# The indirect stores of routed rows in a decoder layer with 64 experts: four under way at a time in place of three

## The diff under test

A constant goes from 3 to 4. It sets how many stores earlier the one is that GpSimd waits for before it issues the next, and how many of a batch's last stores the readers of `xs` and the writers of the row buffers wait for. The number of stores, their data and their order stay; the gathers of the results at the end keep their own constant of 3.

```diff
@@ -44,7 +44,7 @@
 ROWS_AT, WEIGH_GAP, COMBINE_AT = 20, 6, 88
 HIDDEN_AT, ADD_AT, DENSE_AT = 76, 72, 86
 GROUPS = E // 4
-SENT_AHEAD, GOT_AHEAD = 3, 3
+SENT_AHEAD, GOT_AHEAD = 4, 3
 UP_AT = 4
 CROSS_AT = 64640
 XPV_AT = CROSS_AT + 88192
```

## The computation

```python
# x (16, 128, 256), ctx (16, 128, 256): 16 sequences of 128 tokens, one decoder layer
x = x + self_attention(layernorm(x))        # 32 heads of 8; compressed, selected and window branches
x = x + cross_attention(layernorm(x), ctx)  # 8 heads

def _moe_forward(hidden_states, ...):       # on layernorm(x): T = 2048 rows, E = 64 experts, K = 8
    shared_out = jax.nn.silu(x @ shared_gate_w) * (x @ shared_up_w) @ shared_down_w
    router_logits = x @ gate_w
    probs = jax.nn.softmax(router_logits.astype(jnp.float32), axis=-1)
    topk_w, topk_idx = lax.top_k(probs, K)
    topk_w = topk_w / jnp.sum(topk_w, axis=-1, keepdims=True)
    combine = jnp.zeros((T, E), dtype=x.dtype).at[jnp.arange(T)[:, None], topk_idx].add(topk_w)
    def body(acc, ws):
        gw, uw, dw, c = ws
        hdn = jax.nn.silu(x @ gw) * (x @ uw)
        return (acc + c[:, None] * (hdn @ dw), None)
    expert_out, _ = lax.scan(body, jnp.zeros_like(x), (expert_gate_w, expert_up_w, expert_down_w, combine.T))
    out = expert_out + jax.nn.sigmoid(x @ shared_expert_gate_w) * shared_out
```

## The kernel as it stood

| | before |
|---|---|
| time, median of 3 runs | 935.54 us (931.46 to 937.35) |
| profiled execution, its own time | 934.05 us |
| its span | 932.2 us |
| granted TensorE clock, mean | 0.943 |
| TensorE busy | 831.4 us (89%) |
| VectorE busy | 654.3 us (70%) |
| ScalarE busy | 536.7 us (58%) |
| GpSimd busy | 565.8 us (61%) |
| DMA, mean over the span | 149 GB/s |

### Its profile

One profiled execution on the slowest core, in us unless ns is written; L12 is line 12 of the kernel. 1 busy time (PEld: TensorE's weight loads), 2 busy tenths in 40 slices (PEclk: granted clock), 3 DMA queues, 4 the chain that ended last, 5 costly groups with the idle time before them and its releaser, 6 DMA issues.

```text
span 932.2 us, 21352 instructions
## 1 busy us (share of the span) xinstructions
PE 831.4 (89%) x6381; PEld 654.9 (70%) x6381; DVE 654.3 (70%) x1972; ACT 536.7 (58%) x1381; POOL 565.8 (61%) x752
## 2 busy tenths in 40 slices
PE   5987999999999999987878788636999999999898
PEld 3766777777777777755556555425899989998555
DVE  6856777878778778687777777651555676666765
ACT  2433766676666777655655556423777777777322
POOL 3686667566676786200257767666698255556774
PEclk9995999999999999998998999756999999999999
DMA  6210121222222212167885553736767799998632
GB/s 162 64 27 10 52 74 56 77 64 86 60 80 77 57 47 46 48 146 231 250 266 180 174 174 104 247 135 196 237 211 219 238 291 294 299 296 279 204 111 87
DMA packets 125900, 138.83 MB, mean 149 GB/s; under 512 B 25174, under 2 KB 111766, under 8 KB 125790
## 3 DMA queue, kind: packets, MB, share of 16 engines
q1 hardware_dynamic: 114270, 106.01, 38.3%
q0 software_dynamic: 11520, 31.47, 10.8%
HBM read 76.44 MB, written 60.83 MB: 147 GB/s over the span
## 4 chain that ended last, share of the span: by engine, by line
PE 62%; DVE 19%; DMA 8%; issue 4%; POOL 4%; SPq 2%; ACT 1%; DVEq 0%; ACTq 0%; POOLq 0%
PE bank L2342 8%; PE bank L2359 8%; DVE xmax L1531 5%; PE bank L2332 4%; PE bank L774 3%; POOL xs L1841 3%; PE bank L776 3%; PE bank L726 3%; PE bank L803 3%; PE bank L2161 3%; DMA xs<-xrow,slot_idx 3%; PE bank L715 2%; PE bank L2351 2%; DMA got_rows<-ys,slot_idx 2%; PE bank L807 2%
## 5 line engine op out<-in xcount | busy, mean ns | idle before, releaser
L2515 POOL DMA_INDIRECT got_rows<-ys,slot_idx x120 | 117.7, 981 | 85.6 <-DMA got_rows<-ys,slot_idx 40.5
L964 ACT ACTIVATE probs<-bank 128x512 f32<-128x512 f32 x192 | 113.9, 604 | 86.6 <-PE bank L776 49.5
L1841 POOL DMA_INDIRECT xs<-xrow,slot_idx x120 | 115.8, 965 | 63.4 <-DMA xs<-xrow,slot_idx 29.9
L2432 DVE TENSOR_TENSOR hid_s<-gate_s,bank 128x128 f32<-128x128 f32 x184 | 52.8, 287 | 98.1 <-ACT gate_s L2401 97.8
L2342 PE MATMUL bank<-up_res,x_turned 128*128 (+1 forms) x736 | 115.1, 280 | 0.4 <-DVE hid_s L2432 0.4
L1697 ACT ACTIVATE probs<-bank 128x512 f32<-128x512 f32 x128 | 75.5, 597 | 68.3 <-PE bank L1598 67.0
L2359 PE MATMUL bank<-down_res,hid_t 128*128 (+1 forms) x368 | 110.5, 383 | 0.1
L1531 DVE TENSOR_REDUCE xmax<-bank 128x2 f32<-128x512 f32 x128 | 86.1, 685 | 33.3 <-PE bank L1521 32.9
L2342 PEld LDWEIGHTS bank<-up_res,x_turned 128*128 128x128 f32 x736 | 98.9, 195 | 1.8 <-issue 1.0
L774 PE MATMUL bank<-query,keys 128*128 128x256 f32 x256 | 83.0, 348 | 0.5 <-ACT probs L964 0.4
L1087 DVE TENSOR_REDUCE blockmax<-bank 128x32 f32<-128x512 f32 x96 | 63.2, 687 | 27.3 <-PE bank L726 27.2
(11 more groups left out here) (390 smaller groups left out, 2250.7 us busy)
## 6 DMA issues: line engine op xcount, KB each, us to landing
ys<-y_tile SPq DMA_DIRECT2D x62, 256.0 KB
xs<-zero_b SPq DMA_DIRECT2D x16, 512.0 KB, 3.2
up_res<-in_w_up SPq DMA_DIRECT2D x6, 1280.0 KB
ys<-xn SPq DMA_DIRECT2D x30, 256.0 KB
keys_x<-key_rows_x SPq DMA_DIRECT2D x32, 192.0 KB
ctx_in<-in_ctx SPq DMA_DIRECT2D x32, 128.0 KB, 2.5
key_rows_x<-ctx_hi SPq DMA_DIRECT2D x256, 16.0 KB, 1.5
query_x<-xq_rows_hi SPq DMA_DIRECT2D x64, 64.0 KB
```

What stands on the lines that cost most here:

```text
L964: nc.scalar.activation(probs[:, u, :], SCORE[u % 2][:], ACT.Exp, scale=SCALE)\
L1841: nc.gpsimd.indirect_dma_start(out=xs, out_offset=bass.IndirectOffsetOnAxis(ap=slot_idx[:, r, k:k + 1], axis=0), in_=xrow[r % XROW_RING][: ...
L2515: nc.gpsimd.indirect_dma_start(out=got_rows[:, g % GOT_RING, :], out_offset=None, in_=ys[0:T * (E + 8 * r + 8), :], in_offset=bass.Indirec ...
```

## On the chip

Run time went down by 0.57%.

| | before | after |
|---|---|---|
| time, median of 20 runs | 935.81 us (931.46 to 940.34) | 929.8 us (925.8 to 934.58) |
| ratio after / before | | 0.9943, 95% interval 0.9925 to 0.996 |
| span of the profiled execution | 932.2 us | 930.1 us |
| issue of store 72 (first of the tenth batch) | 568.43 us | 568.95 us |
| issue of the last store, 119 | 636.13 us | 632.46 us |

The kernel became 0.57% faster by the ratio, 5.3 us of 935.8 (3.7 to 7.0 by the interval; the two medians lie 6.0 us apart). Single executions scatter over 9 us, so the train, which a trace shows for its one execution, is the better measure of the mechanism, and the median over many runs that of the worth.

A forecast was written before the change was run, and what follows sets the result against it. Behind 568 us the chain was taken to stay on GpSimd's store issue, then sorted rows and expert tiles; 3 us less waiting at 597 to 612 us takes 935.5 us to 932.5 us, 8 times in 10 between 928.5 and 937.

The forecast's parts named there:

- Only the late waits count: GpSimd's waits for stores up to 568 us cost nothing; time saved there becomes a longer wait for slot numbers.
- the slot numbers of later batches are ready well ahead: Behind 568 us, GpSimd's stores of later batches find their slot numbers ready well ahead, and nothing is added.
- The train moves all behind it: Behind 568 us, shortening GpSimd's stores should move the last store, load of sorted rows, expert tiles and everything behind them.
- How much a fourth store buys: At 597 to 612 us, waits exceed the 0.30 us step by 6.2 us; a fourth store gains 3 us.
- a fixed share of the DMA engines for the stores: From 595.22 to 611.81 us, a fourth store only puts GpSimd one store ahead: 2.1 us gained.
- an unchanged landing time divided by four in place of three: In the same stretch, latency stays and 2.1 us per store becomes 1.6 us: 4 us gained in all.
- I take 3 us: The gain taken for the waits at 597 to 612 us, from estimates of 2.1 and 4 us.
- GpSimd's own rate rules: Behind the 597 to 612 us stretch DMA engines idle at 0.25 and GpSimd's issue rate sets the pace.
- Crowding out the weight loads: Four stores delay weight and context loads; chain some 3 us longer, about 938 us; chance of over 1% slower 0.05.

## Review

### Why the forecast was right, and where its size was off

The forecast was a gain of 3 us, from 935.5 to 932.5 us, with 928.5 to 937 as the range; 929.8 us was measured, a gain of 5.3 us by the ratio. The mechanism was as forecast. Of the 2 us beyond it the traces put 1.3 us down to a gap that the forecast left out, and it is luck as much as insight that the range held them.

**The cause.** GpSimd issues a routed store every 1.26 us. A store alone lands in 2.40 us; beside eight 512 KB loads of expert weights on full DMA engines (up to 382 GB/s) it took up to 6.7 us. With three under way only 3.8 us are covered, with four 5.06 us; the traces take off about 0.27 us of that, which pass from a landing to the issue that waited for it (a store of 593.95 us landed at 600.68 us, and the next issue came at 600.95 us). Between the tenth batch and the last store, GpSimd's train of issues is what the expert tiles wait for: 67.7 us before, 63.5 us after. With the weight loads held back until the stores were done, three under way already took 61.0 us, with 0.3 us of waits in excess of the plain step in place of 6.45, and four took 59.8 us.

**Only the late waits count: right.** The forecast said that what is saved before 568 us turns into a longer wait for slot numbers. With four under way for the first nine batches alone the ratio was 0.999 (0.997 to 1.001) and the wait for slot numbers rose from 8.4 to 19.2 us; with four from the tenth batch on alone it was 0.9947 (0.9929 to 0.9964), against 0.9943 for both. The forecast also said that the slot numbers of later batches are ready well ahead. That was close for the next batch: its numbers were written at 578.18 us, and the store ahead of its first one ended at 578.22 us. The two batches behind it had 2.1 and 7.3 us from their slot numbers to their first store.

**The train moves all behind it: right.** Over the runs whose time TensorE's waits for weights don't spoil, the time follows the train. A train of 67.6 us (four under way early only) gave a ratio of 0.999, and 63.7 us (four late only) gave 0.9947. In two more runs the weight loads were spread, each issued only when a further three stores had landed: 69.6 us with three under way gave 1.0022, and 61.1 us with four gave 0.9918. The 8.5 us between the ends of this row are 1.04% of the 933.8 us before, 9.7 us, so about one for one within the intervals. In the single pair of traces, 3.7 us of the last store's shift was 2.1 us in the span; that pair can't say whether something was lost on the way, as executions scatter by more.

**How much a fourth store buys: right for the waits, but the train gained more.** The forecast weighed two cases: a fixed share of the DMA engines for the stores (2.1 us) and an unchanged landing time divided by four in place of three (4 us), and took 3 us. It looked at eight stores that took 2.07 us each, from 595.22 to 611.81 us. After the change the same eight took 1.72 us each, from 595.50 to 609.26 us: 2.8 us less, as much as the excess waits fell (6.45 to 3.67 us). So the term "I take 3 us" was well sized for what it stood for, between the two cases and equal to neither. In its mechanism the second case fits: the landing time on the chain hardly changed (6.73 and 5.81 us before, 6.71 and 6.02 us after), and the stores' queue moved 1.34 MB in place of 1.14 MB from 597 to 612 us. But a third more stores under way didn't give a third more bytes, so its 4 us did not come.

What the forecast put at nothing is the rest of the train's 4.2 us. It took it that behind 612 us GpSimd's own rate rules. Yet 1.26 us of the gain is the gap before store 113, which the trace of before has and that of after has not. The pair with four under way only early or only late repeats it: a gap of 1.57 us with three under way late, none with four. Its cause wasn't found, and one run with four under way has it too, so it isn't shown that the change removes it. What the median has beyond the 4.2 us lies inside the interval and has no cause in the trace.

**Crowding out the weight loads: no harm is seen.** The forecast's way to the other side was that four stores at a time delay the loads that TensorE waits for. From 597 to 612 us their queue moved 3.73 MB after, 3.63 MB before, the three issued in that time took 10.8 us to land in place of 10.5, and TensorE began the experts 3.8 us earlier, still waiting for sorted rows and not for weights. The Trainium skill, page "DMA: Bandwidth & Descriptors", section "SWDGE vs HWDGE vs iDMA", says that the software- and hardware-made transfers feed different queues of a DMA engine, and that it takes them in turn. The trace doesn't contradict that: the hardware queue kept about 72% of the engines in both kernels, but the software queue's 20 to 23% shows no equal share.

**A store by itself.** The same page, section "Anatomy of one DMA — SWDGE (gpsimd) path", gives the time of one DMA as about 2.0 us and the bytes at 436 GB/s. For 128 KB that is an estimate of 2.3 us; the runs show 2.40 us where nothing runs beside the stores. By that estimate about two under way would suffice at one issue every 1.26 us; beside the weight loads the measured 6.7 us decides.

### What to carry to other kernels

How many transfers should be under way is the landing time in the busiest stretch, and the 0.27 us behind a landing, divided by the issue interval: here 2.40 us against 1.26 us for quiet DMA engines, 4.2 to 5.2 us beside spread loads and up to 6.7 us beside loads back to back. For 6.7 us that comes to six; with four, 3.67 us of waits were left, and no run tried more. Sum only the waits behind the last point where the issuing engine still waits for its input; those before it move to that wait. And spreading a competing load gains nothing as long as each store's hold-up stays above what is covered: with three under way the spread loads left the time as it was (ratio 1.0022, 0.9999 to 1.0046), with four, whose cover the hold-ups hardly exceeded, the train was 2.4 us shorter than with the loads back to back.

### What the runs showed that was not expected

- Spreading the weight loads with three under way didn't shorten the train (69.6 us, 67.7 us before) or the waits beside these loads (6.9 us in excess of the plain step, 6.45 us before; another 1.4 us of waits came before the first of the loads), while the DMA engines' share from 590 to 612 us fell from 0.85 to 0.58. A DMA share well under 1 doesn't mean that a small store beside the load lands fast: it took 4.2 to 4.9 us in place of 2.40 us.
- Before store 113 GpSimd sat idle 1.15 to 1.72 us for nothing that the profile shows, always before the same store. All four traces with three under way from store 72 on have it (the kernel before, four under way early only, weight loads spread, weight loads held back). Of the four with four under way only the one with the loads spread has it. No run was made to find what it is; it is up to 1.4 us of a train.
